# A DRAM scratch array of distances in another layout

### Which function is being tuned?

```python
def _align_one(small, large):             # vmapped over the 16 batches
    D = sqrt(max(aa + bb - 2 * small @ large.T, 0))     # 56 x 1500 distances
    R = _dtw_cost(D)      # R[i,j] = D[i,j] + min(R[i-1,j], R[i,j-1], R[i-1,j-1])
    i_idx, j_idx, valid = _backtrack(R, T_small, T_large)
    ...                   # rows of small added along the path
x = x + tanh(g_xattn[0]) * vmap(_align_one)(layernorm(x), ctx)
...                       # expert layer, attention, expert layer
```

### Which lines change?

`dist` was laid out as pair of blocks, batch, row, 2 x 189 values. It becomes batch, block, row, 189 values. A store of a unit's half, one transfer of 1512 B runs for two batches, becomes two transfers, one for each batch, in 756 B runs. A read of a block was 16 x 56 runs of 756 B; it is now one run of 56 x 189 values (42,336 B) for each of 16 partitions, except for the last block, which is narrower and is read in short runs as before. The waits count four transfers a unit.

```diff
-        DR = nc.dram_tensor("dist", (NBLK // 2, NB, NQ, 2 * SW), F32, kind="Internal").ap()
+        DR = nc.dram_tensor("dist", (NB, NBLK, NQ, SW), F32, kind="Internal").ap()
...
                 for h in range(2):
-                    sp.dma_start(DR[kk, 4 * q + h:4 * q + 4:2].rearrange("u j c -> j u c"),
-                                 Dt[64 * h:64 * h + NQ, r].rearrange("p u k c -> p u (k c)")).then_inc(d_wr[r], 16)
+                    for u in range(2):
+                        sp.dma_start(DR[4 * q + 2 * u + h, 2 * kk:2 * kk + 2].rearrange("k j c -> j k c"),
+                                     Dt[64 * h:64 * h + NQ, r, u]).then_inc(d_wr[r], 16)
 
             def read(kk):
                 for i in range(4):
-                    sp.wait_ge(d_wr[i], 32 * (kk + 1))
+                    sp.wait_ge(d_wr[i], 64 * (kk + 1))
                 for k in (2 * kk, 2 * kk + 1):
-                    w = min(SW, NK - BR * k + 1)
-                    sp.dma_start(Rv[k::NBLK, 1 + LAG * k:1 + LAG * k + NQ, 0:w],
-                                 DR[kk, :, :, SW * (k % 2):SW * (k % 2) + w]).then_inc(in_d[k], 16)
+                    if k == NBLK - 1:
+                        w = NK - BR * k + 1
+                        sp.dma_start(Rv[k::NBLK, 1 + LAG * k:1 + LAG * k + NQ, 0:w], DR[:, k, :, 0:w]).then_inc(in_d[k], 16)
+                        continue
+                    sp.dma_start(R[k::NBLK, SW * (1 + LAG * k):SW * (1 + LAG * k + NQ)],
+                                 DR[:, k].rearrange("b j c -> b (j c)")).then_inc(in_d[k], 16)
...
-                    dve.wait_ge(d_wr[r], 32 * (n // 4))
+                    dve.wait_ge(d_wr[r], 64 * (n // 4))
```

### Where does the old version spend its time?

One profiled execution on the slowest core, in us unless ns is written; L12 is line 12 of the kernel. 1 busy time (PEld: TensorE's weight loads), 2 busy tenths in 40 slices (PEclk: granted clock), 3 DMA queues, 4 the chain that ended last, 5 costly groups with the idle time before them and its releaser, 6 DMA issues.

```text
span 563.4 us, 7181 instructions
## 1 busy us (share of the span) xinstructions
PE 382.0 (68%) x2427; PEld 248.4 (44%) x2427; DVE 364.3 (65%) x1003; ACT 214.0 (38%) x382; POOL 83.6 (15%) x98
## 2 busy tenths in 40 slices
PE   1797785888870420006977999766666656999996
PEld 0343332444430120002964767635555535666664
DVE  4542366999970788886742338586999655665543
ACT  3276365788870030002714334315354512322221
POOL 9000013344430000000020000005535200000000
PEclk9999695555555585555897999966789556899999
DMA  9979888334554533200038000000000000000001
GB/s 275 380 242 262 194 186 179 141 129 147 157 135 115 157 130 132 102 0 1 2 104 300 1 1 1 1 0 1 1 2 1 2 3 0 1 0 2 1 0 33
DMA packets 36024, 49.62 MB, mean 88 GB/s; under 512 B 4239, under 2 KB 33408, under 8 KB 35600
## 3 DMA queue, kind: packets, MB, share of 16 engines
q1 hardware_dynamic: 35984, 49.12, 29.1%
HBM read 37.94 MB, written 5.88 MB: 78 GB/s over the span
## 4 chain that ended last, share of the span: by engine, by line
PE 40%; DVE 36%; DMA 7%; SPq 6%; issue 5%; ACT 4%; POOL 1%; DVEq 0%; ACTq 0%; POOLq 0%
PE PS L603 9%; SPq L396 5%; PE PS L613 5%; PE PS L575 4%; DVE mrow L1055 4%; PE PS L771 4%; DVE R L1035 4%; PE PS L773 4%; DVE mrow L1057 3%; PE PS L492 3%; DVE R L1184 3%; PE PS L499 3%; DVE mtmp L1205 3%; DVE CA L1201 3%; DMA dist<-CA 3%
## 5 line engine op out<-in xcount | busy, mean ns | idle before, releaser
L1123 DVE SCALAR_TENSOR_TENSOR X<-PS,sm,X 128x128 f32<-128x128 f32 x128 | 36.0, 345 | 36.5 <-PE PS L603 36.2
L508 PEld LDWEIGHTS PS<-R,cst 128*128 128x128 f32 x138 | 32.9, 297 | 48.9 <-DVE R L1035 39.0
L434 POOL TENSOR_TENSOR diff<-R 128x188 f32<-128x188 f32 x70 | 35.0, 499 | 115.1 <-DVE PS L1028 114.4
L508 PE MATMUL PS<-R,cst 128*128 128x1 f32 x138 | 38.5, 348 | 15.3 <-DVE R L1035 9.1
L449 POOL TENSOR_TENSOR CA<-CA,mnew 112x2000 f32<-112x2000 f32 x8 | 28.2, 3530 | 120.5 <-DVE mnew L1209 120.5
L1035 DVE TENSOR_TENSOR_SCAN R<-PS,R 128x188 f32<-128x188 f32 x70 | 42.2, 603 | 4.9 <-ACT R L814 4.9
L492 PE MATMUL PS<-CA,cst 128*64 128x376 f32 x128 | 30.1, 551 | 21.1 <-ACT CA L801 12.8
L1014 DVE TENSOR_SCALAR CA<-PS,st 128x376 f32<-128x376 f32 x32 | 19.4, 609 | 37.9 <-PE PS L499 26.0
L561 PE MATMUL PS<-HS,cst 128*128 128x456 f32 x4 | 3.4, 1008 | 57.5 <-DVE HS L1067 57.5
L727 PE MATMUL PS<-cst,CA 112*125 112x112 f32 x128 | 25.2, 368 | 24.3 <-ACT CA L926 23.5
L960 ACT ACTIVATE CA<-PS 128x448 f32<-128x448 f32 x32 | 17.4, 545 | 57.1 <-PE PS L773 53.9
(11 more groups left out here) (185 smaller groups left out, 794.3 us busy)
## 6 DMA issues: line engine op xcount, KB each, us to landing
VM<-in_ctxT SPq DMA_DIRECT2D x8, 752.0 KB, 10.3
CA<-in_ctx SPq DMA_DIRECT2D x1, 6000.0 KB
R<-in_ctx SPq DMA_DIRECT2D x1, 6000.0 KB
dist<-CA SPq DMA_DIRECT2D x32, 165.4 KB
R<-dist SPq DMA_DIRECT2D x7, 661.5 KB, 9.2
VM<-R SPq DMA_DIRECT2D x56, 82.2 KB, 2.2
CA<-in_ctxT SPq DMA_DIRECT2D x4, 752.0 KB, 11.5
VM<-in_ctxT SPq DMA_DIRECT2D x4, 744.0 KB, 8.0
```

What stands on the lines that cost most here:

```text
L434: pool.tensor_tensor(slot(diff[:, (t - 1) // 2 % 3], t - 1), Rv[:, t - 1, 1:SW], Rv[:, t - 1, 0:BR], ALU.subtract).then_inc(v_g, 1)
L508: pe.matmul(PS[:, 7, t:t + 1], C("shift"), Rv[:, t, BR:BR + 1], start=True, stop=True).then_inc(w_shift, 1)
L1123: ins = dve.scalar_tensor_tensor(X[:, 4 * th + t, :], PS[:, 6 + th, 128 * t:128 * t + 128], cf[:, 4 * th + t, e:e + 1], X[:, 4 * th + t, : ...
```

### What were the times without the change?

| | us |
|---|---|
| time, median of 3 runs | 564.17 (563.38 to 566.19) |
| the profiled execution: its time, and its span | 565.24, 563.4 |
| busy in the span: TensorE, VectorE, ScalarE | 382.0, 364.3, 214.0 |
| issue of one store of distances on SyncE's queue, median and longest of 32 | 0.402, 3.256 |
| one read back, issue to landing, median | 9.2 |
| SyncE's wait for landed stores ahead of the reads, sum of 6 | 15.7 |
| last scan of the wave starts at | 164.4 |

### What did the forecast say?

SyncE's single in-order queue, carrying key loads, stores, reads and the context load, was taken to bound the stage. 4 + 2 + 2 - 0.8 - 1 = 6 us of gain gave 558 us, range 551 to 564.5.

### What happened to the run time?

Run time went up by 1.5%.

The changed kernel takes 573.35 us (median of 4, 571.57 to 574.18) against 564.9 us (median of 4, 563.38 to 566.19): ratio 1.0152, 95% interval 1.0128 to 1.0176. It is slower by 8.5 us. The profiled execution took 573.97 us, its span is 571.9 us.

What follows compares the result with a forecast made beforehand.

Steps and rivals of the forecast that it cites:

- 8 us gained by long reads: Reads of distances in 42 KB runs: 4 us at VectorE's store, 2 at the last stores, 2 at the context load.
- 1.8 us lost by the stores: Stores of distances: 0.8 us of exposed issue and 1 us for more, shorter runs, set against the gains.
- 0.8 us of exposed issue: SyncE's queue: 32 more store issues of 0.4 us each, of which 0.8 us is exposed at the end.
- 1 us for half as long runs: Stores of distances: twice as many, half as long runs, put at 1 us on the path.
- mostly hidden under units of 2.5 us: SyncE's queue: the 32 added issues of 0.4 us would mostly overlap the units' work, with 0.8 us exposed.
- The strongest case for slower: 756 B stores take twice the time, four transfers fill the queue, four units wait 2 us each: 570 us; slower 0.15.
- 26 GB/s for each engine: DMA rate taken from the context load (131 / 5), making a 42 KB run 1.6 us of data.
- a pair in 4 us instead of 9.17: Estimated time for a pair of reads of distances once they are in 42 KB runs.
- 4 us forecast at the store that holds VectorE near 59.7 us: A read lies ahead of the store that releases VectorE's buffer; its shortening takes about 4 us off.
- the 2 us at the last stores: The last stores lie behind another read; its shortening takes about 2 us off.
- the 2 us at the context load: The last pair of reads, one still short runs, holds the context load's engines some 2 us less.
- the time moves by what the context load moves: The wave ends near 165 us without waiting, so total time shifts by as much as the context load's end.

### Why was the prediction wrong?

The prediction was 558 us (551 to 564.5): 8 us gained by long reads, 1.8 us lost by the stores. Measured: 573.35 us, 8.5 us slower.

**The main cause is the stores.** With the changed kernel's stores (four transfers a unit, 756 B runs) and the reads left in short runs, the kernel took 573.94 us against 564.69 (interval of the difference 7.7 to 13.3 us), all of the loss. I had given them 0.8 us of exposed issue and 1 us for half as long runs; together they cost 9.25 us. This term was mis-sized fivefold.

**What in the stores.** Four transfers a unit with the old 1512 B runs cost 1.8 us; 756 B runs in the old two transfers cost 4.5 us. Both together cost more than the sum, 9.25 us for 6.3 in the medians, where the intervals touch; the traces show it more clearly: the last pair of reads starts 1.7 us later with either alone and 9.1 us later with both. From 37 to 45 us the DMA engines are full (share 1.03 to 1.06); they move 362 GB/s before, 368 with four long transfers, 342 with two short, 309 with four short. SyncE issues a unit's stores in 0.75 to 1.03 us before, in 1.6 to 2.1 us with four long transfers, and in 2.24, 2.53 and 3.38 us for successive units of the changed kernel. With the load of keys behind them its units then start 2.63, 2.73 and 3.12 us apart, where TensorE needs 2.53 us for a unit. So the step that failed is that the added issues would be "mostly hidden under units of 2.5 us": it took 0.4 us for each issue from a queue with room. SyncE then falls behind, the stores land later, and VectorE, which has four buffers, waits for them 21.0 us in all instead of 11.6 (13.2 with four long transfers alone, 12.5 with two short ones). That the queue takes short transfers more slowly while the DMA engines are full is read from the issue times; no run took the key loads away to show that by itself. Nor is it shown whether the longer issues hold the stores up, or only mirror DMA engines that carry them more slowly.

The strongest case for slower, 570 us by short stores and a queue filled by four transfers a unit, named this mechanism, and I gave slower only 0.15. (Its own terms, 2 us for each of four units, make 572 us.) But it rested on short stores taking twice the time: on an idle queue eight units with two transfers each took 14.3 us in 756 B runs and 12.7 us in 1512 B runs.

**The reads.** This term failed too: 8 us forecast, 1.6 measured. I took 26 GB/s for each engine from a load that fills 125 partitions and applied it to runs that each fill one, and so expected a pair in 4 us instead of 9.17. In the changed kernel the long reads landed in 8.6 us, where they took 9.2 before (medians of seven). On an idle queue the 42 KB runs landed in 5.76 us and the 756 B runs in 5.91 us: run length is nearly nothing. Half the bytes landed in 3.62 us, so 338,688 B take 2.14 us, 158 GB/s for 16 partitions or 9.9 each. The same bytes in the same 42 KB runs took 8.17 us into 16 adjacent partitions, and at most 4.33 us over 128. Between 5.76 and 8.17 us only the destination differs, so where the data goes limits these reads. Hence long reads with the old stores gave 1.6 us (563.1 for 564.69), not 8. Of the 4 us forecast at the store that holds VectorE near 59.7 us, 0.1 came; of the 2 us at the last stores, the last reads began 2.0 us earlier; of the 2 us at the context load, none (it blocked the queue 34.95 us for 34.80). That store was also misread: its issue begins at 48.42 us and the 9.21 us count from 50.46.

The Trainium skill, "SBUF — State Buffer", section "Door 1: The DMA port swizzle", says that DMA bandwidth depends on how many of 16 ports the partitions reach, and that groups of four neighbouring partitions share one. By its map 16 partitions at stride 8 reach 8 ports, 16 adjacent ones 4, and 128 all 16. The order of the three landings agrees (5.76, 8.17, 4.33 us). Its 27.2 GB/s a port would make, as an estimate, 218 GB/s at stride 8; the two lengths of read show 158, and the measurement decides.

**What held.** The one queue bounds this stage and what follows it, as I had read: the context load was issued 7.4 us later, blocked the queue 34.98 us (34.80 before), and the last copy came 7.8 us later, out of 8.5 in the time. From the end of that block to the last copy the queue made no pause over 0.5 us in either kernel. So that the time moves by what the context load moves was right, save 0.7 us that arise behind the last copy and were not traced.

### What carries over to other kernels?

Before making the runs of one side of a scratch array longer, measure whether run length bounds it: a transfer that fills few partitions may be limited by them, and then long runs give nothing (5.76 us against 5.91 here). Look at the other side, which pays in shorter runs and more transfers. When all of a stage's transfers leave through one queue whose DMA engines are full, compare the time that the queue takes to issue a unit's transfers with the time of a unit. In this kernel, where the queue fell behind the units, two small costs (1.8 us for more transfers, 4.5 us for shorter runs) became a large one (9.25 us).

### What did the runs show of the hardware that was not expected?

- Each read of 16 long runs is 16 packets instead of 896 (29,864 packets in all for 36,024, with long reads and the old stores), and its landing hardly moves (8.5 us for 9.2).
- Doubling the transfers of the stores added 448 packets under 512 B (4,687 for 4,239), 14 for each of the 32 added transfers.
- Halving the runs raised the DMA engines' busy time for the same bytes by about a tenth (9.4 us for 8.7 on an idle queue), while in the full stage, beside loads and in four transfers a unit, the rate fell from 362 to 309 GB/s. Part of that fall can be another mix of stores and loads in the stretch; it was not separated.
